# Group statistics as columns instead of rows, W made and used in halves, in a convolution-block kernel

### Which function is being tuned?

```python
# layer 0, gn: group norm, 32 groups of 8 channels over all positions
y = gn(x)                                  # per channel: r0 * (x - mean)
s = einsum('cn,nd->cd', y.T, y)            # 256 x 256 scores over 16384 positions
m = softmax(s, axis=-1)
x = x + gamma * (y @ m) + y                # linear in x: x @ W plus a constant row
# layer 1
z = gn(x)                                  # r1 * (x - mean)
crop = z[40:88, 40:88, :].reshape(256, 2304)     # memory order, not channels
cov = centred covariance of crop (256 x 256)
A = cov / trace; 5 Newton-Schulz steps; y = row mean of the root * sqrt(trace)
gate = sigmoid(relu(y @ w1 + b1) @ w2 + b2)      # 256 values
out = x + gate * z
```

### What was edited?

- Small rows: `b1`, `b2`, `gamma` are loaded first, on ScalarE's queue, as three contiguous rows on one partition; TensorE turns them into columns by products of contraction length 1 (`small_columns`, behind group 3), ScalarE copies them behind group 6.
- Sums: batches of four groups, five of them, with other groups given to VectorE; a ring of six slots; TensorE's sums are added by VectorE to `accd`; TensorE makes the column of sums directly.
- Statistics as columns: a block matrix `gavg` averages over groups of 8 in one product. A column is spread to rows by reading it 128 times as stationary operand against the identity (`row_from_column`).
- W in two halves of 128 rows, each with its own semaphore step. W is turned on TensorE and the product is W turned times S (with two more columns, mean and shift), so that channel sums come out as columns.
- Fillers: R, S and E steps are dealt out anew; 26 early pairs instead of 24, the two new ones from staged groups. Crop units wait only for the transposed groups that they read. `T0` stands ahead of two fills on VectorE. Beta is made as a column and spread by TensorE.

The diff's core:

```diff
-DVE_SUMS = (2, 5, 8, 11, 14, 15, 18, 19, 22, 23, 26, 27)
+DVE_SUMS = (4, 5, 10, 11, 16, 17, 18, 19, 22, 23, 26, 27)
-PE_BATCHES = [PE_SUMS[i:i + 2] for i in range(0, len(PE_SUMS), 2)]
+BATCH = 4
+PE_BATCHES = [PE_SUMS[i:i + BATCH] for i in range(0, len(PE_SUMS), BATCH)]
+RELEASED = [max([b[-1] for b in PE_BATCHES if g in b] + [g]) + 1 for g in range(GROUPS)]
+SLOTS = 6
...
-CHAIN = [("sums", "SS", GRAM_BANKS), ("asm", "RRRRRR", GRAM_BANKS), ("rank", "RRS", GRAM_BANKS),
-         ("c8", "S", TP_BANKS), ("c9", "S", TP_BANKS), ("c10", "SS", TP_BANKS), ("crop", "E", TP_BANKS), ("srow", "S", TP_BANKS),
-         ("cov", "EEE", TP_BANKS), ("casm", "ESE", COV_BANKS), ("norm", "SE", ROOT_BANKS)]
+CHAIN = [("sums", "SS", GRAM_BANKS), ("asm", "R", GRAM_BANKS), ("mid", "RR", GRAM_BANKS), ("exp", "R", GRAM_BANKS),
+         ("rank", "RRR", GRAM_BANKS), ("W", "R", GRAM_BANKS),
+         ("h0", "E", TP_BANKS), ("c8", "S", TP_BANKS), ("c9", "S", TP_BANKS), ("c10", "SS", TP_BANKS), ("crop", "EE", TP_BANKS), ("srow", "S", TP_BANKS),
+         ("cov", "EEE", TP_BANKS), ("casm", "EESE", COV_BANKS), ("norm", "SE", ROOT_BANKS)]
-CHAIN += [("w1", "EE", ROOT_BANKS), ("w2", "EE", ROOT_BANKS), ("gate", "EE", ROOT_BANKS), ("last", "E", ROOT_BANKS)]
+CHAIN += [("w1", "SE", ROOT_BANKS), ("w2", "EE", ROOT_BANKS), ("gate", "EE", ROOT_BANKS), ("last", "E", ROOT_BANKS)]
...
+        def wait_for_slot(eng, g):
+            before = [b for b in range(min(g, KEPT[0])) if slot_of(b) == slot_of(g)]
+            if g not in KEPT and before:
+                eng.wait_ge(gram_read, RELEASED[before[-1]])
...
+            pool.wait_ge(e["r0"], 1)
+            pool.wait_ge(small_done, 1)
+            g.tensor_tensor(gr0col[:, :], r0col[:, :], gam.broadcast_to([P, KB]), ALU.mult).then_inc(e["gr0"], 1)
...
+            act.dma_start(small_row[:, 0:C], b1.rearrange("(a n) -> a n", a=1)).then_inc(small_in, 16)
+            act.dma_start(small_row[:, C:2 * C], b2.rearrange("(a n) -> a n", a=1)).then_inc(small_in, 16)
+            act.dma_start(small_row[:, 2 * C:2 * C + 1], gamma.rearrange("(a n) -> a n", a=1)).then_inc(small_in, 16)
...
+            act.wait_ge(e["sums"], 1)
+            copy(mom[:, 0, :], sums_ps).then_inc(e["scol"], 1)
+            act.wait_ge(e["mean_ps"], 1)
+            copy(mcol, mean_ps)
+            nc.scalar.activation(nmcol[:, :], mean_ps, ACT.Copy, scale=-1.0).then_inc(e["mean"], 1)
...
+            dve.wait_ge(e["psum_done"], 1)
+            link(tt(accd[:, 0:C], accd[:, 0:C], ROW[:, 0:C], ALU.add))
+            tt(accd[:, 0:C], accd[:, 0:C], ROW[:, C:2 * C], ALU.add).then_inc(e["fold_d"], 1)
+            pieces(("gram1", "gram"), ("e0", "e1", "u0", "u1"), lambda: diagonal(1))
+            diagonal(0)
+            dve.wait_ge(e["mean"], 1)
+            stt(out=nshcol[:, :], in0=mcol, scalar=float(N), in1=mom[:, 0, :], op0=ALU.mult, op1=ALU.subtract)
+            link(tt(sqm[:, :], mcol, mcol, ALU.mult))
+            dve.wait_ge(e["sq_ps"], 1)
+            stt(out=vecol[:, :], in0=sq_ps, scalar=EPS, in1=sqm[:, :], op0=ALU.add, op1=ALU.subtract).then_inc(e["ve"], 1)
             dve.wait_ge(e["S"], 1)
             link(whole())
-            dve.wait_ge(e["sums"], 1)
-            v.reduce_sum(gst[:, 0, :], groups(ROW[:, 0:C]), AX.X)
-            for last in row_to_column(scol, ROW[:, 0:C]):
-                link(last)
...
+            dve.wait_ge(e["gr0"], 1)
+            for k in range(KB):
+                dve.wait_ge(e["den"], k + 1)
+                link(v.reciprocal(rden[:, k:k + 1], den[:, k:k + 1]))
+                link(tt(acol[:, k:k + 1], gr0col[:, k:k + 1], rden[:, k:k + 1], ALU.mult))
+                stt(out=Wm[:, k, :], in0=V[:, k, :], scalar=acol[:, k:k + 1], in1=dgW[:, k, :],
+                           op0=ALU.mult, op1=ALU.add).then_inc(e["W"], 1)
...
+            dve.wait_ge(e["w_turned"], 1)
+            link(cp(w_turned[:, :, :], w_turned_ps))
+            for m in range(KB):
+                dve.wait_ge(e["WS"], m + 1)
+                cp(mean_sum_sq[:, m, 0:2], halves[m][:, C:C + 2])
+                last = v.tensor_tensor_reduce(out=Q[:, m, :], in0=halves[m][:, 0:C], in1=w_turned[:, m, :], scale=1.0, scalar=0.0,
+                                              op0=ALU.mult, op1=ALU.add, accum_out=mean_sum_sq[:, m, 2:3])
+            last.then_inc(e["ymom"], 1)
+            dve.wait_ge(e["ymom_ps"], 1)
+            for k in range(KB):
+                last = ts(sqm[:, k:k + 1], ymean_ps[:, k:k + 1], ymean_ps[:, k:k + 1], None, ALU.mult)
+            link(last)
+            stt(out=vecol[:, :], in0=ysq_ps, scalar=EPS, in1=sqm[:, :], op0=ALU.add, op1=ALU.subtract).then_inc(e["ve1"], 1)
...
             ts(trm[:, 0:1], tr[:, 0:1], 1.0 / M, None, ALU.mult).then_inc(e["trm"], 1)
-            fill("cov")
-            fill("casm")
             for k in range(KB):
                 dve.wait_ge(e["A"], k + 1)
                 stt(out=T0m[:, k, :], in0=A[:, k, :], scalar=-0.5, in1=i15[:, k, :], op0=ALU.mult,
                     op1=ALU.add).then_inc(e["T0"], 1)
+            fill("cov")
+            fill("casm")
...
+            def row_from_column(column, ready, ps, done):
                 pe.wait_ge(e[ready], 1)
                 for k in range(KB):
-                    last = mm(ps[:, k * P:(k + 1) * P], onesf[:, :], dgr[:, k, :], start=True, stop=True)
+                    last = mm(ps[:, k * P:(k + 1) * P], column[:, k:k + 1].broadcast_to([P, P]), ident, start=True, stop=True)
...
+                if gr == GROUPS - 2:
+                    pe.wait_ge(l_done, GROUPS)
+                    channel_sums(PE_BATCHES[-1]).then_inc(e["psum_done"], 1)
...
             pe.wait_ge(e["fold_d"], 1)
+            for m in range(KB):
+                last = mm(sums_ps[:, m:m + 1], accd[:, m * P:(m + 1) * P], onesf[:, 0:1], start=True, stop=True)
+            last.then_inc(e["sums"], 1)
+            fill("asm")
+            pe.wait_ge(e["scol"], 1)
+            mm(mean_ps, gavg, mom[:, 0, :], start=True, stop=True).then_inc(e["mean_ps"], 1)
             transposed_pieces(("e0", "e1", "u0")).then_inc(e["S"], 1)
+            pe.wait_ge(e["dcol"], KB)
+            mm(sq_ps, gavg, mom[:, 1, :], start=True, stop=True).then_inc(e["sq_ps"], 1)
+            for k in range(KB):
+                last = mm(ROW[:, k * C:(k + 1) * C], mom[:, 0, k:k + 1].broadcast_to([P, P]), ident_gavg[:, :], start=True, stop=True)
+            last.then_inc(e["srows"], 1)
+            pe.wait_ge(e["ve"], 1)
+            fill("mid")
+            fill("exp")
+            row_from_column(r0col, "r0", COL[:, 0:C], "r0row")
             fill("rank")
-            unused_products(COL[:, 0:C], 12)
             pe.wait_ge(e["Sc"], 1)
+            unused_products(X0[:, 0:C], 10)
+            pe.wait_ge(e["mstat"], 1)
+            for k in range(KB):
+                pe.wait_ge(e["W"], k + 1)
+                for m in range(KB):
+                    last = nc.tensor.transpose(w_turned_ps[:, m, k * P:(k + 1) * P], Wm[:, k, m * P:(m + 1) * P], ident)
+                if k == KB - 1:
+                    last.then_inc(e["w_turned"], 1)
+                for m in range(KB):
+                    last = mm(halves[m][:, 0:C + 2], Wm[:, k, m * P:(m + 1) * P], Sc_v[:, k, :], start=(k == 0), stop=(k == KB - 1))
+                    if k == KB - 1:
+                        last.then_inc(e["WS"], 1)
+            fill("W")
...
+            row_from_column(alphacol, "alphacol", COL[:, C:2 * C], "alpha")
+            row_from_column(betacol, "betacol", G0[:, 0:C], "beta_ps")
```

More of the change, by code:

```diff
@@ L189, in build @@
         nscol = sb("nscol", [P, KB])
[L190 to L196, removed]
+        small_row, small = work[0:1, SLOTS_END:SLOTS_END + 2 * C + 1], sb("small", [P, 2 * KB + 1])
+        b1c, b2c, gam = small[:, 0:KB], small[:, KB:2 * KB], small[:, 2 * KB:2 * KB + 1]
+        mom = sb("mom", [P, 2, KB])
+        sqm, mean_sum_sq = sb("sqm", [P, KB]), sb("mean_sum_sq", [P, KB, 3])
+        s_row, unused = over(C), sb("unused", [P, C])
         alpha, beta = accd[:, 0:C], accd[:, C:2 * C]
[L198 to L201, removed]
+        nmcol, nshcol, r0col, c0col = (sb(n, [P, KB]) for n in ("nmcol", "nshcol", "r0col", "c0col"))
+        scol, qcol, alphacol, betacol = (sb(n, [P, KB]) for n in ("scol", "qcol", "alphacol", "betacol"))
         mx, nmx, den = sb("mx", [P, KB]), sb("nmx", [P, KB]), sb("den", [P, KB])
-        rden, acol = sb("rden", [P, KB]), sb("acol", [P, KB])
-        ycol, bzcol, r1col, nb1 = (sb(n, [P, KB]) for n in ("ycol", "bzcol", "r1col", "nb1"))
-        stat = sb("stat", [P, 2, KB, P])
+        rden, acol, gr0col = sb("rden", [P, KB]), sb("acol", [P, KB]), sb("gr0col", [P, KB])
+        bzcol, r1col, nb1 = (sb(n, [P, KB]) for n in ("bzcol", "r1col", "nb1"))
         Wm, wsp, wf = sb("Wm", [P, KB, C]), sb("wsp", [P, KB, 2, C], f16), sb("wf", [P, KB, 2, C], f16)
@@ L255, in build, with sum_and_mean_rows @@
         e = {n: sem("e_" + n) for n in (
```

(19 more changed lines are left out.)

259 lines of the change are left out of this document (104 added, 155 removed).

### Where does the old version spend its time?

How to read it: one execution, slowest core, us unless ns; L and a number is a source line. 1 busy time by engine, 2 the same in 40 slices (tenths; PEclk the granted TensorE clock), 3 DMA queues, 4 the chain that set the end, 5 groups by cost and what they waited for, 6 DMA issues and landing times.

```text
span 216.4 us, 3695 instructions; the slowest of 8 cores (213.8 to 216.4 us)
## 1 busy us (share of the span) xinstructions
PE 197.7 (91%) x1486; PEld 141.2 (65%) x1486; DVE 162.4 (75%) x278; ACT 94.0 (43%) x128; POOL 35.5 (16%) x44
## 2 busy tenths in 40 slices
PE   2898979799999859899999699999999999999994
PEld 2444434344445747454469588899988888888883
DVE  4569867999997994799885565476299999855553
ACT  3445635567625575298834777675440000000000
POOL 2000000000000102100000000000069999910000
PEclk9999999999999996999999999999999999999999
DMA  7999599999999999163889299999916899999955
GB/s 179 281 301 335 190 324 330 312 321 333 228 177 192 186 204 196 32 91 72 162 159 167 43 174 208 179 106 224 204 36 265 323 371 345 348 346 339 354 229 197
DMA packets 67505, 49.01 MB, mean 226 GB/s; under 512 B 60064, under 2 KB 60576, under 8 KB 65824
## 3 DMA queue, kind: packets, MB, share of 16 engines
q1 hardware_dynamic: 65472, 42.48, 80.3%
q10 hardware_dynamic: 2016, 6.29, 8.2%
HBM read 17.30 MB, written 16.78 MB: 157 GB/s over the span
## 4 chain that ended last, share of the span: by engine, by line
PE 54%; DVE 7%; ACT 3%; issue 1%; POOL 0%; DVEq 0%; ACTq 0%
PE TP L867 15%; PE G L867 8%; PE ROW L867 7%; PE X L867 4%; PE G L881 3%; PE MAT L867 2%; PE X L881 2%; PE COL L889 2%; PE G L1005 2%; PE G L1006 1%; ACT parts L450 1%; PE X L996 1%; PE ROW L895 1%; PE MAT L881 1%; PE ROW L1014 1%
## 5 line engine op out<-in xcount | busy, mean ns | idle before, releaser
L951 PE MATMUL G<-parts 128*128 128x512 f16 x92 | 35.9, 391 | 2.6 <-DVE parts L585 2.6
L585 DVE TENSOR_TENSOR parts<-xs,parts 128x1024 f16<-128x1024 f32 x24 | 28.5, 1221 | 9.9 <-ACT parts L401 9.8
L526 DVE TENSOR_TENSOR kept<-xs,kept 128x1024 f16<-128x1024 f32 x20 | 24.2, 1223 | 13.0 <-ACT kept L401 13.0
L401 ACT ACTIVATE parts<-xs 128x1024 f16<-128x1024 f32 x24 | 24.4, 1051 | 21.7 <-DMA xs<-in_x 21.7
L401 ACT ACTIVATE kept<-xs 128x1024 f16<-128x1024 f32 x28 | 28.8, 1051 | 9.7 <-DMA xs<-kept 4.9
L952 PE MATMUL G<-parts 128*128 128x384 f16 x92 | 30.7, 334 | 0.0
L951 PEld LDWEIGHTS G<-parts 128*128 128x128 f16 x92 | 9.1, 99 | 17.9 <-DVE parts L585 5.5
L867 PE MATMUL TP<-wsp,xs 128*128 128x256 f16 x168 | 20.3, 272 | 0.0
L395 POOL TENSOR_TENSOR xs<-xs,rest 128x512 f32<-128x512 f32 x12 | 15.6, 1304 | 27.6 <-DVE rest L810 27.6
L867 PE MATMUL G<-wf,xs 128*128 128x256 f16 x168 | 19.5, 273 | 0.0
L867 PEld LDWEIGHTS TP<-wsp,xs 128*128 128x128 f16 x168 | 16.4, 100 | 2.7 <-issue 0.4
(11 more groups left out here) (235 smaller groups left out, 327.8 us busy)
## 6 DMA issues: line engine op xcount, KB each, us to landing
xs<-in_x SPq DMA_DIRECT2D x13, 1024.0 KB, 22.2
out<-xs SPq DMA_DIRECT2D x19, 512.0 KB, 6.4
out<-xs ACTq DMA_DIRECT2D x10, 512.0 KB, 8.6
xs<-in_x SPq DMA_DIRECT2D x6, 512.0 KB, 8.5
out<-xs ACTq DMA_DIRECT2D x4, 256.0 KB, 2.4
out<-xs SPq DMA_DIRECT2D x2, 256.0 KB, 2.2
xs<-kept SPq DMA_TRANSPOSE x28, 4.9
kept<-in_L_conv_w SPq DMA_DIRECT2D x16, 16.0 KB, 1.9
```

The source lines that it names most:

```text
L401: copy = lambda o, i: nc.scalar.activation(o, i, ACT.Copy)
L526: tt(at[:, :, C:2 * C], xs[:, t0:t0 + AG, :], at[:, :, 0:C], ALU.subtract).then_inc(sl_done, 1)
L585: tt(half_of(gr)[:, :, C:2 * C], x_g, half_of(gr)[:, :, 0:C], ALU.subtract).then_inc(l_done, 1)
L951: mm(G0[:, :], h[:, 0:P], h, **io[t])
```

### What were the times without the change?

| | value |
|---|---|
| median of 3 runs | 218.15 us (217.69 to 218.79) |
| profiled execution | 218.26 us, span of its slowest core 216.4 us |
| spans of the 8 cores | 213.8 to 216.4 us |
| VectorE, ScalarE, GpSimd busy | 162.4, 94.0, 35.5 us |
| HBM read and written | 17.30 and 16.78 MB |

### What happened to the run time?

Faster: a run takes 4.4% less time than it did.

The changed kernel took 208.6 us, the median of four runs (208.04, 208.38, 208.82 and 240.74), for 217.92 of the kernel before beside it: a ratio of 0.956 without the last, with an interval from 0.951 to 0.961. The forecast was 206.7, in a range from 204.7 to 210.5. The profiled execution took 208.38 us for 218.26, 9.88 less where 11.55 were expected. Its span is 206.1 (216.4), so 2.28 us lie outside it for 1.86. In some executions, among them that of 240.74 us, five of six of e3 and all of e1 and e10, pairs of cores show a granted clock of 0.82 to 0.87 and take some 20 to 35 us more; these cores are left out of every comparison, and what brings this on is open.

The account below looks back on a forecast made before the run. VectorE bounded loading, a serial chain of small work 69 to 91 us, TensorE from 99 us on. From 218.26: -1.35 - 3.2 - 0.1 - 5.1 + 0.1 - 1.9 = -11.55 gives 206.7 us, range 204.7 to 210.5.

Parts of the forecast that it names:

- (a): Loading, to the second diagonal's end: small rows at head, batches and six slots bring -1.35 us, bounds 0 and -2.3.
- (b): Second diagonal to scores: statistics as columns take 3.3 us for 6.53, so -3.2 us.
- (c): Scores to the whole of W: W in halves takes 3.6 us for 3.73, so -0.1 us.
- (d): W to first crop eviction: W turned times S at 2.4 GHz takes 4.5 us for 9.58, -5.1; unit 3 late, +0.1.
- (e): From the crop stage to the end: TensorE's own account, with moved fillers and T0 ahead, brings -1.9 us.
- Rivals 1 and 5: Clock falls ahead of W, 209.2 us, chance 0.15; or stays 1.2 GHz through the crop Gram, 224, chance 0.03.
- 3 and 4: Stores or moved staging step take back late gain, 208.2 us, 0.10; small rows land late again, 209.7, 0.04.
- rival 2: Loading: the dip isn't the small rows' doing, so -1.35 us goes: 208.0 us, chance 0.10.

Follow-up runs that it names:

- e3: Changed kernel with batches of two, the old choice of VectorE's groups, and the old small loads added behind the eighth load: mean span 205.4 us.
- e1: Changed kernel with batches of two and the old choice of VectorE's groups: median 231.9 us, set by low-clock cores; mean span at full clock 204.2 us.
- e10: Changed kernel with batches of three channel sums for four, VectorE's groups as changed: 234.2 us, with cores at the lower clock.
- e2: Changed kernel that also issues the old small loads behind the eighth load, into columns nobody reads: 209.5 us, ratio 0.962 to the kernel before.
- e4: Kernel before without its three small loads, constants in their place: 216.85 us, ratio 0.996 to the kernel before.
- e12: Changed kernel with batches of two for four, VectorE's groups as changed: 208.0 us, ratio 0.953 to the kernel before.
- e7: Changed kernel with TensorE waiting for both halves of W: 210.0 us, ratio 0.964 to the kernel before.
- e6: Kernel before with 30 unused products for 12 ahead of W: 216.9 us, ratio 0.998 to the kernel before.
- e8: Changed kernel with T0 behind the two fills on VectorE again: 210.4 us, ratio 0.968 to the kernel before.
- e11: Changed kernel as it is, run again on the chip of batches of two: 210.5 us, ratio 0.964 to the kernel before.
- e5: Changed kernel without the ten unused products ahead of W: 209.2 us, ratio 0.961 to the kernel before.

### Why was the prediction right, and where it was wrong?

The time lies in the range, and four of the five steps came out at their size on the slowest core; the forecast itself is 1.9 us below the median of 208.6. What failed is step (a), and the sentence that edits leave what lies outside the span alone.

(a) Small rows at head, batches, six slots: **wrong, in two terms**. The dip does belong to the small rows (e2), but where 2.3 us were taken for it, it is worth 1.0 to 1.2 us (e4, and e3 over e1). And "up to 0.3 us on ScalarE, hidden by VectorE's queue" is idle time of 3.0 and 4.2 us, most of it the slot's (e12), and VectorE's queue hides all but 0.99 us of the second and up to 0.41 of the first. For group 18 the working compared a load at 39.96, a time of the old axis with the dip in it, with the batch's end at 40.1. Without the dip the load is there by 37.11 (e12), and the copy behind the batch still starts at 39.0 to 40.7, as TensorE is busy without a gap from 25 to 40 us. The gain moved the load ahead of the slot and turned into a wait for it. For group 12 the batch's end was taken too early: 27.4, where the copy behind it starts at 28.8 to 30.5 on the eight cores. On the mean of the cores the sum of (a) is nothing for -1.35; batches of two give 0.95 of it back at the second diagonal (e12), and the old choice of VectorE's groups as much again (e1).

(b) Statistics as columns: right, 3.47 us for 3.3. Neither the column read 128 times (four products in 1.11 us, with the last one's drain) nor VectorE's strided reads of `ROW` (0.88 for two, as rows of before) cost the premium that was allowed for. No run undoes this part by itself; the size is read from its stretch.

(c) W in halves: right, 3.49 for 3.6. What it brings stands in (d), 0.79 us by e7.

(d) W turned times S: the size was right, 4.58 for 4.5; **one of its reasons was incomplete**. The prediction put the slow stretch down to the clock. On its core the staging subtraction in VectorE's queue, the row at 84.77, lay under it, and an end to the clock's fall alone would have brought about 0.1 us. The prediction counted the moved step at `w1`, where it went, and gave it no part in the stretch that it left. That the 5.0 us on this core need it follows from e6 and the rows beside it; no run puts the step back into the changed kernel. The size came out right all the same, because it was added up from the new stretch's own work, in which the step does not stand.

(e) From the crop stage on: right in sum, 123.82 us for 123.8 expected. The idle time before the root's first product is gone, and putting `T0` back behind the fills brings 1.02 of it back (e8). Three lines of the changed kernel late in the span:

```profile
115.55 1.90 PE L888 MATMUL G<-work,rest 128*128 128x257 f32 x8
...
150.45 1.48 DVE L814 TENSOR_TENSOR wf<-work,wf 128x512 f16<-128x512 f32 x1
...
152.72 1.47 PE L873 MATMUL X<-wf,xs 128*128 128x256 f16 x12
```

One marker was wrong: "late products back to back from about 148". They start at 152.72. The prediction's own count gives that: 38 late products of 1.31 us, back from the last one's end at 202.7, make 152.9. TensorE has no idle time before it either, as early products fill it. The stores fit: the span ends 3.4 us behind TensorE's last product, for 3.2 before, and VectorE's last addition and the last store fill that in both.

Outside the span 0.42 us more passed than before, and the prediction had it unchanged. That is no chance of one execution: the changed kernel has 2.14 to 2.28 us there in its four runs and e11 2.20 to 2.31, the kernel before 1.68 to 1.89 in all of its runs beside the experiments. Why is open.

Rivals 1 and 5 (the clock) fall with a granted clock of 1.00 from 70 to 118 us on all eight cores, and with e5; 2 with e2; 3 and 4 with the late rows, and with small rows on ScalarE's queue that delay nothing. The range held because it reached far enough above the forecast, not because one of its cases was this one: the time comes near rival 2's 208.0, as the gain of (a) did go, but the cause was the slots and not another source of the dip.

### What carries over to other kernels?

Before a buffer is shared by larger batches, write for each slot which work its next user asks for, and compare it with the loads' new times, not those of the profile in which the loads were held up. When a stall is removed, follow every instruction that stands in the reader's queue between the producer and the reader: two delays over one another look like the one that the trace names, and taking one away brings next to nothing (e6). Cores of one profile that differ in only one of the two tell them apart. And count a moved step at the place it leaves as well as at the place it goes to.

### What did the runs show of the hardware?

VectorE's subtraction that ends W's split took 1.48 us at 150.45, where the same shape took 0.69. Now GpSimd is at work beside it, here on the same core of the changed kernel:

```profile
150.11 1.27 POOL L407 TENSOR_TENSOR xs<-xs,rest 128x512 f32<-128x512 f32 x1 [25.79 <-DVE rest L810]
```

It is done by 151.38, and the subtraction 0.55 us later. The Trainium skill ("SBUF — State Buffer", Who interferes with whom) says that a VectorE instruction with both inputs in SBUF contends with a GpSimd instruction that reads SBUF, and that the later one waits until the first is through; the trace agrees in one instance, with 0.79 us for it. TensorE's next product on that part starts at 152.72, 0.79 behind its end at 151.93, so it cost nothing here.
